# A transformer layer with a mixture of experts: three programs joined into one, routing in one go, padding rows written beforehand

### Which function is being tuned?

```python
x = x + attention(layernorm(x), ctx, ctx, tau, delta)        # 16 heads, 64 keys per sequence
n = layernorm(x)
shared = silu(n @ sh_up_w + sh_up_b) @ sh_down_w + sh_down_b
scores = softmax(n @ gate_w.T)
topk_w, topk_i = top_k(scores, 2)                            # weights normalised to sum 1
comb = sum of one_hot(topk_i, 8) * topk_w
h = silu(einsum('nd,edh->neh', n, up_w) + up_b)
ye = einsum('neh,ehd->ned', h, down_w) + down_b
x = x + einsum('ned,ne->nd', ye, comb) + shared
```

### What was edited?

All three blocks become one: each engine has a single program, the loops are written out, and semaphores alone order the work. The scatter takes its rows from the buffers that the shared expert reads (8 buffers that stay, then a ring of 6), so that rows are loaded once. The whole of `sorted_rows` is filled with zero rows during attention, in 26 stores, and the 14 scatters of zero rows go. The shared expert's first two up products stand between the last steps of attention. VectorE does the routing without work of the shared expert between its steps, apart from the two halves that stand before and after the first shared tile. The first slot's rows are loaded by the queue of SyncE two tiles before the shared expert's end.

```diff
+                    f = n - 2
+                    if 0 <= f < 2 * FILLS:
...
+                        u, s = f % 2, f // 2 * FILL
+                        sp.dma_start(sorted_rows[s * SB:(s + FILL) * SB, :].rearrange(
+                            "(s u p) c -> p u s c", u=2, p=P)[:, u],
+                            zero_rows[u].unsqueeze(1).to_broadcast([P, FILL, ROW])).then_inc(filled, 16)
...
+                    if n == TILES - 3:
+
+                        sp.wait_ge(turned, TILES)
+                        wait_all_scattered(sp)
+                        load_slot(sp, 0)
...
-                def load(i, tile):
-                    pool.dma_start(sc_rows[:, i, 0:D], tile).then_inc(sc_loaded[i], 16)
...
-                            for i in range(2 * t, min(2 * t + 2, PADS)):
...
-                                pool.indirect_dma_start(
-                                    out=sorted_rows[:, :],
-                                    out_offset=bass.IndirectOffsetOnAxis(ap=pad_pos[:, pad:pad + 1].bitcast(U32),
-                                                                         axis=0),
-                                    in_=zero_row, in_offset=None).then_inc(pads_scattered, 16)
...
+                pool.wait_ge(routed, 1)
+                pool.wait_ge(filled, 16 * 2 * FILLS)
+                for k in range(2):
+                    pool.wait_ge(xrow_stored[k], 16 * TILES // 2)
+                for n in range(TILES):
+                    row = row_buf(n)
+                    wait_row(pool, n)
+                    pool.tensor_copy(row[:, D:RBUF].bitcast(I32), meta[:, n, :].bitcast(I32)).then_inc(meta_copied, 1)
+                    pool.wait_ge(meta_copied, n + 1)
+                    done = front_scattered if n < FRONT else ring_scattered[(n - FRONT) % RING]
+                    for k in range(TOPK):
+                        pool.indirect_dma_start(
+                            out=sorted_rows[:, :],
+                            out_offset=bass.IndirectOffsetOnAxis(ap=row[:, ROW + k:ROW + k + 1].bitcast(U32), axis=0),
+                            in_=row[:, 0:ROW], in_offset=None).then_inc(done, 16)
+                    m = n + 4
+                    if FRONT + RING <= m < TILES:
+
+                        wait_scattered(pool, m - RING)
+                        pool.wait_ge(turned, m - RING + 1)
+                        reload_row(pool, m)
...
+                split_hidden(0)
+                dve.wait_ge(oturn_done, TILES)
+                dve.wait_ge(filled, 16 * 2 * FILLS)
+                step(dve.memset(meta[:, :, 2 * E + 1:META], 0.0))
+                pick_first()
+                pick_second()
+                for n in range(TILES):
+                    if n + 1 < TILES:
+                        split_hidden(n + 1)
...
+                    if n == 0:
+                        up_to = sum_tiles()
+                        end = start_experts(up_to)
+                        weigh()
+                        place_pairs(up_to)
+                        place_slots(end)
...
+                n_turn(TILES - 2)
+                project_o(TILES - 1)
+                gate_product(TILES - 2)
+                shared_up(0)
+                shared_up(1)
+                n_turn(TILES - 1)
+                gate_product(TILES - 1)
...
+                for n in range(TILES):
+                    if 2 <= n + 1 < TILES:
+                        shared_up(n + 1)
+                    if n + 2 < TILES:
+                        row_turn(n + 2)
+                    if n == 0:
+
+                        pe.wait_ge(picked, 1)
...
+                    shared_down(n)
```

More of the change, by code:

```diff
@@ L58 @@
 XROW = 2 * D
+RBUF = ROW + TOPK
+RING, FRONT = 6, 8
+FILLS = 13
+FILL = SLOTS // FILLS
 HI, LO = 0, 1
@@ L217, in rt @@
             return v.rearrange("p (a c) -> p a c", a=a) if c > 1 else v
-        assert cuts["ffn"] <= ARENA, cuts["ffn"]
-        def parts(row):
-            return row[:, 0:D].bitcast(F16).rearrange("p (h n) -> p h n", h=2)
+        N_IOTA = SLOTS + TILES + E
+        iota_i = rt(1, N_IOTA).rearrange("p a c -> p (a c)").bitcast(I32)
+        iota_f = rt(1, N_IOTA).rearrange("p a c -> p (a c)")
+        slot_f, thresholds, ranks_f = (iota_f[:, 0:SLOTS], iota_f[:, SLOTS:SLOTS + TILES],
+                                       iota_f[:, SLOTS + TILES:N_IOTA])
+        before = rt(1, P, F16).rearrange("p a c -> p (a c)")
+        ones_m = rt(1, P, F16).rearrange("p a c -> p (a c)")
+        picks16 = rt(dt=F16)
+        shifted, masked, scratch8, expd = rt(), rt(), rt(), rt()
+        first_hot, second_hot, places_f = rt(), rt(), rt()
+        PAD_T, PAD_E = TILES // 2, E // 2
+        sums = [rt(PAD_T + TILES), rt(PAD_T + TILES)]
+        totals_pad = rt(PAD_T + TILES)
+        top, second, w_first, w_second, total, found = (rt(c=1) for _ in range(6))
+        pos_f = rt(c=1)
+        counts = rt(E, TILES)
+        used_count_pad, starts = rt(2, PAD_E + E), rt(2, E)
+        used_count = used_count_pad[:, :, PAD_E:]
+        used, count = used_count[:, 0, :], used_count[:, 1, :]
+        ends = [rt(2, PAD_E + E), rt(2, PAD_E + E)]
+        base = rt(E, 1)
+        slot_ge = rt(SLOTS, E)
+        slot_sum = rt(SLOTS, 1)
+        assert cuts["rt"] <= FFN0
         psum = ctx.enter_context(nc.psum_tensor("psum", [P, 8, 512], F32))
@@ L286, in build_program @@
         wst_hi, wst_split = sem("wst_hi"), sem("wst_split")
[L288 to L311, removed]
@@ L313, in there @@
-        def there(first, last, t):
-            return not (first and t < 0) and not (last and t >= TB)
+        consts2, iotas_ready, picked, prefix_done, shifted_done, second_done, exps_done, routed, slots_placed = (
+            sem("consts2"), sem("iotas_ready"), sem("picked"), sem("prefix_done"), sem("shifted_done"),
+            sem("second_done"), sem("exps_done"), sem("routed"), sem("slots_placed"))
+        route_step, downb_loaded, meta_copied = sem("route_step"), sem("downb_loaded"), sem("meta_copied")
@@ new lines, in build_program, with chunks_of, late_weights @@
+        POOL_CHUNKS = 6
+        PER_PLACE = 2 * KB
+        LATE_CHUNKS = (PLACES - EARLY) * PER_PLACE
+        CHUNK_TILES = ((0, 1), (2,), (3,), (4, 5), (6,), (7,))
+        def chunks_of(n):
+            group = n // len(CHUNK_TILES)
+            if group >= PLACES - EARLY:
+                return ()
+            return tuple(group * PER_PLACE + j for j in CHUNK_TILES[n % len(CHUNK_TILES)])
+        def late_weights(c, h):
+            j = c % PER_PLACE
+            return weights[:, EARLY + c // PER_PLACE, j // KB, h, j % KB, :]
@@ L365, in batch @@
[L365 to L388, removed]
@@ L395, in _ @@
+                for n in range(1, SLOTS):
+                    load_slot(sp, n)
             @block.scalar
@@ new lines, in row_turned, with shared_silu @@
+                def row_turned(m):
+                    act.wait_ge(turned, m + 1)
+                    if m >= 2:
+                        act.wait_ge(up_done, m - 1)
+                    act.activation(eT[:, m % 2], eturn16_ps[m % 2], ACT.Copy).then_inc(eT_ready, 1)
+                def shared_silu(m):
+                    act.wait_ge(up_done, m + 1)
+                    if m >= 1:
+                        act.wait_ge(hidden_split, m)
+                    for k in range(KB):
+                        cols = slice(k * P, (k + 1) * P)
+                        ins = act.activation(hid[:, cols], up_ps[m % 2][:, cols], ACT.Silu,
+                                             bias=upb[:, k:k + 1], scale=1.0 / WSCALE)
+                    ins.then_inc(silu_done, 1)
@@ new lines, in _ @@
+                for n in range(TILES):
+                    act.wait_ge(pturn_done, n + 1)
+                    act.wait_ge(att_done, n)
+                    act.activation(pT, probT_ps, ACT.Copy).then_inc(pT_ready, 1)
+                    if n >= 2:
+                        n_turned(n - 2)
+                    if n + 1 < TILES:
+                        exps(n + 1)
+                    if n >= 1:
+                        guess_2(n)
+                    if TB + n < TILES:
+                        x_turned(TB + n, 4 * (n // 4) + 4)
+                    if n == 1:
+                        act.wait_ge(wo_split, 1)
+                    act.wait_ge(wstage_loaded[n % 2], 16 * (n // 2 + 1))
+                    act.activation(early_weights(n, HI), wstage[:, n % 2, :], ACT.Copy, scale=WSCALE
+                                   ).then_inc(wst_hi, 1)
+                    q = n + KB + 1
+                    if q < TILES and n % 4 != 3:
+                        q_out(q, 4 * (q // KB) - 4)
+                    if n >= 1:
+                        n_hi(n - 1)
+                    if q < TILES and n % 4 == 3:
+                        q_out(q, 4 * (q // KB) - 4)
+                    if TB + n + 1 < TILES:
+                        guess_1((n + 1) % 2, n + 1)
+                    act.wait_ge(oturn_done, n + 1)
+                    act.activation(oT, turn16_ps, ACT.Copy).then_inc(oT_ready, 1)
```

(164 more changed lines are left out.)

1259 lines of the change are left out of this document (493 added, 766 removed).

### What does the profiler show before the change?

How to read it: one execution, slowest core, us unless ns; L and a number is a source line. 1 busy time by engine, 2 the same in 40 slices (tenths; PEclk the granted TensorE clock), 3 DMA queues, 4 the chain that set the end, 5 groups by cost and what they waited for, 6 DMA issues and landing times. The chain is left out here.

```text
span 1125.9 us, 24360 instructions
## 1 busy us (share of the span) xinstructions
PE 1000.9 (89%) x8570; PEld 663.8 (59%) x8570; DVE 607.0 (54%) x1101; ACT 533.8 (47%) x918; POOL 482.5 (43%) x412
## 2 busy tenths in 40 slices
PE   3889999998999986599999940999999999999995
PEld 2445566565655554367777730776676666666663
DVE  6838998897989676266444420333333333333332
ACT  2358878886887765354545410232333233323221
POOL 3235565665666554225555662133223223323322
PEclk9989999999999998699999985899999999999998
DMA  9002323332332222468999974566666666666654
GB/s 323 33 1 94 123 96 114 121 109 89 116 111 104 95 85 85 160 197 308 357 350 364 354 275 109 97 97 107 106 99 107 105 108 102 102 112 96 107 87 56
DMA packets 154538, 159.37 MB, mean 142 GB/s; under 512 B 100163, under 2 KB 100678, under 8 KB 154310
## 3 DMA queue, kind: packets, MB, share of 16 engines
q1 hardware_dynamic: 132576, 106.36, 31.4%
q0 software_dynamic: 20032, 50.25, 21.2%
q10 hardware_dynamic: 1830, 1.36, 0.4%
HBM read 69.95 MB, written 67.54 MB: 122 GB/s over the span
## 5 line engine op out<-in xcount | busy, mean ns | idle before, releaser
L329 PE MATMUL psum<-arena 128*128 128x256 f16 (+2 forms) x3576 | 589.7, 326 | 42.4 <-DMA arena<-sorted_rows 42.2
L329 PEld LDWEIGHTS psum<-arena 128*128 (+1 forms) x3576 | 349.6, 99 | 258.2 <-issue 51.1
L1460 POOL DMA_INDIRECT out<-arena x78 | 121.0, 1551 | 310.5 <-DVE arena L1490 310.2
L321 PE MATMUL psum<-small,arena 128*128 128x128 f16 x1536 | 114.4, 226 | 59.0 <-POOL arena L552 19.3
L1476 DVE CAST arena<-arena 128x512 f16<-128x512 f32 x78 | 33.3, 427 | 207.2 <-ACT arena L1434 207.2
L321 PEld LDWEIGHTS psum<-small,arena 128*128 128x128 f16 x1536 | 93.0, 101 | 82.4 <-issue 34.1
L1434 ACT ACTIVATE arena<-psum,small 128x256 f32<-128x256 f32 x156 | 65.4, 470 | 159.0 <-PE psum L329 159.0
L1445 ACT ACTIVATE arena<-arena 128x512 f32 x78 | 56.2, 722 | 172.6 <-DVE arena L1490 172.6
L557 POOL TENSOR_TENSOR arena<-arena 128x1024 f16<-128x1024 f32 x32 | 68.1, 2128 | 98.5 <-ACT arena L459 98.5
L1490 DVE SCALAR_TENSOR_TENSOR arena<-psum,arena 128x512 f32<-128x512 f32 x78 | 58.5, 751 | 95.9 <-PE psum L329 92.2
L992 PEld LDWEIGHTS psum<-arena 128*128 128x128 f16 x1536 | 89.7, 97 | 7.1
(11 more groups left out here) (161 smaller groups left out, 1172.7 us busy)
## 6 DMA issues: line engine op xcount, KB each, us to landing
arena<-in_ffn_w SPq DMA_DIRECT2D x72, 256.0 KB, 3.3
xrows<-arena SPq DMA_DIRECT2D x32, 512.0 KB, 2.6
arena<-xrows SPq DMA_DIRECT2D x64, 256.0 KB, 5.9
arena<-in_x SPq DMA_DIRECT2D x57, 256.0 KB, 3.0
arena<-xrows POOLq DMA_DIRECT2D x32, 256.0 KB, 5.9
out<-arena SPq DMA_DIRECT2D x32, 256.0 KB, 5.5
arena<-in_down_b SPq DMA_DIRECT2D x1, 2304.0 KB, 13.0
arena<-in_x SPq DMA_DIRECT2D x2, 1024.0 KB, 8.8
```

Source lines behind the costliest of these rows:

```text
L321: last = eng.transpose(dst[:, h, k, :], src_hi_lo[:, h, k * P:(k + 1) * P], ident)
L329: last = eng.matmul(dst, lhs(a, k), rhs(c, k), start=(n == 0), stop=(n == 3 * KB - 1))
L1460: pool.indirect_dma_start(out=out[:, :], out_offset=bass.IndirectOffsetOnAxis(ap=slot_meta[:, n % NMETA, u, 0:1].bitcast(U32), axis=0), in ...
```

### How long did it take before?

| what | before |
|---|---|
| median of 3 runs | 1125.93 us (1122.96 to 1129.18) |
| the profiled execution | 1127.47 us, span 1125.9 us |
| TensorE busy (products) | 1000.9 us, 89% of the span |
| VectorE, ScalarE, GpSimd busy | 607.0, 533.8, 482.5 us |
| DMA, mean share of the 16 engines in 560 to 620 us | 0.99, at 358 GB/s |
| DMA, the same in 40 to 460 us | 0.27, at 91 GB/s |
| TensorE busy in 40 to 460 us | 382.64 of 420 us |

### Did it help?

Change in run time: -4.2%.

The changed kernel takes 1079.11 us (median of 4 runs, 1078.7 to 1080.14); the kernel before took 1126.36 us beside it. The ratio is 0.9575, with a 95% interval of 0.9549 to 0.9601: 47 us less. The profiled execution took 1080.14 us, with a span of 1078.4 us.

The account below looks back on a forecast made before the run. TensorE was taken to bound the kernel nearly everywhere, except while waiting for slot 0. From 1126 us, 40 for that wait, 3 for the clock and 4 for zero stores and first seam gave 1079 us, 1062 to 1095 in 8 of 10.

Parts of the forecast that it names:

- The wait for slot 0 goes: Between shared expert and slots: earlier scatters let slot 0 load by 648 to 663 us, removing about 40 of 42.9 us.
- The scatters' start and pace: Behind the routing: scatters start near 493 us and cost 5.0, perhaps 4.6 us per tile, instead of 5.56.
- the forecast 13 us for drain, issue and load: After the last scatter, issued at about 635 to 650 us: some 13 us until slot 0's rows are there.
- TensorE's shared tiles end "near 657 us" as before: End of the shared expert: TensorE still finishes near 657 us, two up products filling idle time before the routing.
- its 4 us for the zero stores and the first seam: Zero stores, some 21 MB where DMA is little used, and the first seam: 4 us of gain or loss.
- attention would stay as it was: In attention: the forecast sum names no separate gain or loss from a changed length.
- one wait of some 6 us: In the shared expert: shared tile 2 must wait some 6 us for VectorE.
- About 3 us from the clock: Entry into the slots: about 3 us gained because TensorE avoids the 0.82 clock of 704 to 720 us.
- The zero stores are free: Zero stores fall where DMA is little used; with the first seam, given 4 us of gain or loss.
- the strongest way to a slower kernel: Each zero store delays next loads and row store about 2.5 us, 26 times: 65 us, about 1144 us; slower 0.04.

### Why was the prediction right, and where its steps missed?

The measured 1079.11 us is the number forecast, 1079. The main cause is the one it named: TensorE stood still for 42.2 us between the shared expert and slot 0, waiting for sorted rows, and after the change it goes from the last shared product at 656.66 us straight into slot 0, with a single later wait of 1.2 us for slot 1. Of the 47 us, 42 are this wait. The shared tiles ended 5.3 us earlier and the entry into the slots got 1.3 us shorter, and behind the last output 1.4 us were lost. The 5.3 us are what two larger amounts left over, 12.1 us gained in attention, which was not forecast, and 6.8 us lost in the shared tiles. That the sum met the time to within 1 us is luck; that the wait would go is not.

**The wait for slot 0 goes: held.** Forecast were about 40 of 42.9 us; the wait of 42.2 us went whole. In the kernel before it is made up of four parts: 24.7 us until the last scatter's bar ends (686.6 us), 2.2 us until its rows have landed, 9.06 us in which GpSimd drains at the end of its block while all others stand at the barrier, and some 6 us for slot 0's load. The drain (ns, start us), and TensorE, its granted clock, and the DMA engines beside it:

```profile
L1037 POOLq DRAIN  x1: 9056/9056/9056, 688.8 to 688.8; - x1
```

```profile
688.00:698.00 10.00, 0.00 (x0) 0.50 0.00 0
```

Which parts of the change shorten the wait was tested. On the kernel before, storing the zeros during attention in place of 14 scatters shortened it by 16.9 us (14 x 1.27 us is 17.8) and the time by 15 us. Writing out the loops, together with taking out a semaphore increment behind some waits, shortened the time by 16 us, 12 of them in attention. Both together gave 34 us, 1092.2 us. The last 13 us came with the joined program: on the changed kernel, holding back slot 0's load until the shared output was stored, as the old barrier did, cost 8.4 us. With the loops written out and the zeros stored early, the drain still took 7.9 us of TensorE's wait; joined, no drain stands between the stages. That it is a large part of these 13 us is read from the traces: no run took it out alone. How the 13 us divide among the drain, the early load, the single load of each row and the earlier routing was not isolated.

**The scatters' start and pace: start right for the wrong reason, pace quicker than forecast.** Forecast was a start near 493 us, at the end of some 24 us of routing; it was 494.9 us. Routing did take 24.8 us, but it began at 454.0 us, 14 us earlier than before, and ended at 478.8 us; GpSimd was still at its six weight chunks. Forecast were 4.6 to 5.0 us per tile; it was 4.1. The prediction left out that the gap between copy and scatter falls from 0.82 to 0.28 us, and that the scatters, early on, need not wait for loads. The gap goes with a semaphore increment that the joined program no longer has; in the kernel before it is the same 0.82 us inside GpSimd's loop and outside. The end time has room for this: with 14 scatters added the last one came 7.2 us later, and the time stayed at 1079.0 us. What sets slot 0's load in the changed kernel is its place in the queue, at 650.7 us, so the forecast 13 us for drain, issue and load behind the last scatter (17.5 us in the kernel before, with the drain) did not come up at all.

**TensorE's shared tiles end "near 657 us" as before: the number came out, the reason did not.** Before, they ended at 661.9 us, not 657: the 4.07 us of work that the prediction read behind 657 us were the end of the shared tiles. And after, 656.7 us comes from two things, for which the prediction had only its 4 us for the zero stores and the first seam:

- Attention got 12.1 us shorter (the product of tile 31 moved from 444.96 to 432.91 us). The step that failed is that attention would stay as it was. On the kernel before, writing out the loops and taking out the semaphore increments gave 12.4 us alone, so these two together are shown as the cause. In the trace of before, a tile of the first 28 is 11.65 to 12.6 us long, but 16.3 where the loop turns:

```profile
254.33 0.90 PE L898 MATMUL psum<-arena 128*128 x24
...
265.00 1.88 PE L321 MATMUL psum<-small,arena 128*128 128x128 f16 x24 [3.22 <-issue]
266.68 4.09 PE L329 MATMUL psum<-arena 128*128 128x512 f16 x12
...
270.60 0.90 PE L898 MATMUL psum<-arena 128*128 x24
```

  The 3.22 us of issue are the loop's branch on TensorE's own sequencer: at the turn, at 261.1 us, it took 3.61 us, and when the loop was left, at 360.8 us, 0.08 us (shortest, median and longest of the two in ns, first and last start):

```profile
L309 PEldq COMPARE_BRANCH  x2: 82/1846/3609, 261.1 to 360.8; - x2
```

  Behind it 12 products take 4.09 us that take 2.75 at full clock. The same tile after is 11.9 us, with no such wait, so the turn cost 4.4 us. The rest is 0.2 us in each of the other tiles, 0.9 us ahead of the first and 1.4 us in the last five. The 0.2 us stand in the tiles outside the loop as well, so they are not the turn's. VectorE made a semaphore increment in each tile's two norms, and its step there is 0.16 us longer with it; that this is their cause is not shown.

- From there to the end of the shared tiles it took 223.8 us instead of 217.0. Forecast was one wait of some 6 us, for the second half of the routing; it was 7.1 us. Two more were missed. TensorE waits 5.2 us for the first half (the picks), since its two early up products are done by then. And it waits 5.6 us at 583 us, where the queue of SyncE has the 2.3 MB of expert biases (L529), which before were loaded as the shared tiles began (472.0 us), and now stand between the loads of weights:

```profile
570.68 0.37 SPq L529 DMA_DIRECT2D arena<-in_down_b  x1
...
587.16 0.63 ACT L728 ACTIVATE arena<-arena 128x512 f16<-128x512 f32 x1 [9.66 <-DMA arena<-in_ffn_w]
...
588.76 5.30 PE L436 MATMUL psum<-arena 128*128 128x128 f16 x48 [5.56 <-ACT arena L655]
```

  ScalarE waits 9.66 us for a chunk of weights, and the rows that TensorE needs next stand behind it in ScalarE's order. That the biases are the cause is read from the trace, not tested by a run. Of these 18 us of new waits, 7.8 were paid by old ones that got shorter: TensorE's waits for GpSimd's row halves and for row loads fell from 16.4 to 8.6 us, as the early up products and the missing barrier would have it. The other 3 us between 10 and 6.8 are smaller waits that were not followed up.

**About 3 us from the clock: too much.** Forecast were 3 us because TensorE would no longer enter the slots at a low clock. Before, it entered them at a granted clock of 0.82 (704 to 720 us), and from its first product to the first output there were 16.1 us. After, from 656.66 us on, there were 14.8, of which 1.2 are the wait for slot 1. So the slow entry had cost about 2.5 us, and 1.3 were saved. From the first to the last output the slots took 393.3 us before and 393.1 after.

**The zero stores are free: held.** With them on the kernel before, attention's last tile did not move (444.92 against 444.96 us), though the DMA share of 100 to 400 us rose from 0.31 to 0.49. In the changed kernel, which has the stores, a tile of attention takes the same 11.66 us as on the kernel before with loops written out and no stores. So the strongest way to a slower kernel, stores that hold up each tile's loads, did not happen. One profile does not fit: with loops written out and zeros stored on the kernel before, in the longest of its four runs, attention ended 5.3 us later than without the stores, most of it ahead of the first tile and in the last one. Why is open.

### What carries over to other kernels?

Where one engine waits for a long scatter, count what the scattering engine does per tile that does not depend on the data: rows of constants can be written earlier by plain stores, here 15 us for 14 scatters at a stage where the DMA engines had time. When the tail is gone, the seam is next: give out the first load of the next stage while the present stage still has work, here 8.4 us, and see in the trace what the end of a block costs, here a drain of 7.9 to 9.1 us on GpSimd. And after a join, look for what a removed barrier had kept apart, as a bulk load that now stands in the same queue as loads that the critical engine lives on (a wait of 5.6 us here, by the trace). Last, when a run writes out loops, see what else its edit takes out: here a semaphore increment went with them, and part of the gain is not the loops'.

### What was not expected of the hardware?

The turn of a loop can be long on one engine. At the turn of attention's loop the compare-and-branch took TensorE's sequencer 3.61 us, against 0.08 us when the loop was left and 0.04 to 0.07 us on the other engines. TensorE stood still for 3.2 us and went on at a granted clock of 0.66. The Trainium skill (Advanced Engine Details and Errata, section "Control Flow Timing") puts a compare-and-branch at some 108 ns. The 0.08 us are near that; the measured 3.61 us at the turn is far more, and it is what counts here. What takes the time is not shown by a run.

A semaphore increment costs more than its bar. On GpSimd the step from a small instruction to a scatter that needs it took 0.82 us with an increment in between, whose bar is 0.017 us, and 0.28 us without, in the same kernel and outside its loop.

A block that ends with scatters by GpSimd ends late. GpSimd's drain took 7.9 to 9.1 us in all four kernels of three blocks that were traced, and the DMA engines moved nothing meanwhile. Why it takes so long is not shown.

Added DMA traffic cost nothing or much by where it fell: in attention, going from 0.31 to 0.49 busy left the tiles as they were, while in the shared expert, where the DMA engines were already busy all the time (1.01 of 500 to 580 us), 32 further copies of 256 KB made the kernel 12 us longer.
